# Perceiver kernel on 8 cores: the loads, the query rows and the key stores at its beginning are issued in another order and by another engine

**Profiler page.** How to read it: one execution, slowest core, us unless ns; L and a number is a source line. 1 busy time by engine, 2 the same in 40 slices (tenths; PEclk the granted TensorE clock), 3 DMA queues, 4 the chain that set the end, 5 groups by cost and what they waited for, 6 DMA issues and landing times.

```text
span 410.8 us, 7520 instructions; the slowest of 8 cores (403.3 to 410.8 us)
## 1 busy us (share of the span) xinstructions
PE 378.7 (92%) x2916; PEld 234.0 (57%) x2916; DVE 284.6 (69%) x399; ACT 210.2 (51%) x398; POOL 78.2 (19%) x102
## 2 busy tenths in 40 slices
PE   0979679999999999999999998998998999999996
PEld 0445354545555555555544485447888997974553
DVE  5259636878789999999942258997598875923331
ACT  1243234788889999989998823210303426221300
POOL 2700000232448700000000005772100005300000
PEclk9989955999999999999999999999999999999999
DMA  7578951125734399985000199400920000091000
GB/s 159 157 162 198 277 106 42 45 73 171 263 135 113 104 258 236 219 226 149 10 2 2 37 320 335 179 2 0 300 111 2 0 2 0 8 325 79 0 2 6
DMA packets 16534, 49.41 MB, mean 120 GB/s; under 512 B 3394, under 2 KB 8050, under 8 KB 15346
## 3 DMA queue, kind: packets, MB, share of 16 engines
q1 hardware_dynamic: 14276, 46.88, 39.8%
q10 hardware_dynamic: 2224, 2.07, 1.7%
HBM read 39.04 MB, written 8.22 MB: 115 GB/s over the span
## 4 chain that ended last, share of the span: by engine, by line
PE 73%; issue 10%; DVE 9%; ACT 4%; DMA 2%; POOL 1%; ACTq 1%; POOLq 0%; DVEq 0%; SPq 0%
PE ps L794 72%; DVE h_st L1426 3%; DVE ps L1420 2%; DMA ct_raw<-in_ctxT 2%; ACT probs L679 2%; PE ps L1268 1%; DVE mxp L1347 1%; DVE k_lo L1340 1%; ACTq L644 1%; POOL rstd L499 1%; PE ps L810 0%; DVE stats L1322 0%; ACT probs L683 0%; ACT xnT L604 0%; POOL qm_lo L590 0%
## 5 line engine op out<-in xcount | busy, mean ns | idle before, releaser
L1347 DVE TENSOR_REDUCE mxp<-ps 128x2 f32<-128x1024 f32 x128 | 154.6, 1224 | 25.3 <-PE ps L794 24.3
L683 ACT ACTIVATE probs<-ps 128x512 f32<-128x512 f32 x224 | 120.2, 598 | 15.5 <-PE ps L794 6.4
L794 PE MATMUL ps<-k_stack,q_stack 49*128 49x512 f32 x256 | 92.4, 472 | 5.8 <-issue 5.4
L794 PE MATMUL ps<-q_stack,k_stack 49*128 49x256 f32 x512 | 94.1, 317 | 1.2 <-ACT v_all L628 0.7
L794 PEld LDWEIGHTS ps<-q_stack,k_stack 49*128 49x128 f32 x512 | 62.6, 192 | 57.1 <-ACT probs L683 40.0
L794 PE MATMUL ps<-probs,v_all 128*17 128x256 f32 x1024 | 81.9, 392 | 1.0 <-ACT o_raw L687 0.6
L794 PEld LDWEIGHTS ps<-k_stack,q_stack 49*128 49x128 f32 x256 | 45.5, 194 | 12.9 <-issue 10.2
L499 POOL TENSOR_TENSOR rstd<-mv,minus_half 128x2 f32<-128x2 f32 x6 | 4.4, 728 | 161.6 <-DVE mv L1325 161.6
L794 PE MATMUL ps<-ct_raw,w_kv 128*128 128x512 f32 x32 | 20.0, 735 | 11.8 <-DMA ct_raw<-in_ctxT 9.7
L794 PEld LDWEIGHTS ps<-probs,v_all 128*17 128x17 f32 x1024 | 17.1, 95 | 19.4 <-ACT probs L679 1.3
L578 POOL TENSOR_TENSOR hc<-h_st,c_bc 128x256 f32<-128x256 f32 x31 | 21.9, 724 | 17.1 <-DVE h_st L1426 10.4
(11 more groups left out here) (266 smaller groups left out, 549.0 us busy)
## 6 DMA issues: line engine op xcount, KB each, us to landing
w<-in_w SPq DMA_DIRECT2D x8, 2048.0 KB, 16.0
k_stack<-k_parts SPq DMA_DIRECT2D x56, 128.0 KB, 3.2
k_stack<-k_parts SPq DMA_DIRECT2D x56, 64.0 KB, 3.5
ct_raw<-in_ctxT SPq DMA_DIRECT2D x8, 256.0 KB, 9.2
k_parts<-k_hi SPq DMA_DIRECT2D x4, 512.0 KB, 3.3
k_parts<-k_lo SPq DMA_DIRECT2D x4, 512.0 KB, 4.2
w_all<-in_packed SPq DMA_DIRECT2D x2, 1006.0 KB, 7.6
k_parts<-k_hi SPq DMA_DIRECT2D x4, 384.0 KB, 6.6
```

Source lines behind the costliest of these rows:

```text
L683: act.activation(probs[:, g % PRING, :], ps[:, score_bank(p, st, j), :], ACT.Exp, scale=SCALE).then_inc(s("p_ready"), 1)
L794: return pe.matmul(out, lhsT, rhs, start=start, stop=stop, skip_group_check=True)
L1347: dve.tensor_reduce(mxp[:, p % 2, :, qt, c:c + 1], ps[:, bank:bank + 2, :], AX.X, ALU.max).then_inc(s("mx_used"), 1)
```

**Old kernel.**

- median of 3 runs: 411.52 us
- profiled execution, its own time: 412.67 us
- profiled execution, span of the slowest core (core 0): 410.8 us
- spans of cores 1 to 7 in it: 408.7, 403.3, 407.9, 405.9, 408.3, 407.9, 403.5 us
- mean granted TensorE clock of cores 0 and 7: 0.97, 0.977
- busy, core 0: PE / DVE / ACT / POOL: 378.7 / 284.6 / 210.2 / 78.2 us
- first key matmul, core 0: 9.67 us
- query product done, q_hi copied: 17.92 to 18.52 us
- VectorE reductions of maxima (128x1024), mean of one: 1.224 us

**Computes.**

```python
x = x + _L0_xattn_ref(_layernorm(x), ctx_512, Wq, Wkv, Wo)     # x (2, 256, 256), ctx_512 (2, 4096, 128)

def _L0_xattn_ref(x, z, Wq, Wkv, Wo):                          # 16 heads of 16
    Q = (x @ Wq.T).reshape(B, xN, NUM_HEADS, HEAD_DIM)
    KV = (z @ Wkv.T).reshape(B, zN, 2, NUM_HEADS, HEAD_DIM)
    K = KV[:, :, 0]
    V = KV[:, :, 1]
    attn = jnp.einsum('bqhd,bkhd->bhqk', Q, K) * SCALE
    attn = jax.nn.softmax(attn, axis=-1)
    O = jnp.einsum('bhqk,bkhd->bqhd', attn, V).reshape(B, xN, DIM)
    return O @ Wo.T
```

**Patch.**

- SyncE loads only the key columns of pass 0's weights first (`w_kv[:, 0:P]`), then two pieces of context, the query weights, the other six pieces, and last the rest of `w_kv`. It no longer issues the ones, the low query rows or any store of keys, so its queue goes from `stack_k(0, 0..3)` to `load_k(1, c)` directly.
- GpSimd issues the ones (right after their memset), the high and low query rows of pass 0, and all stores of keys; it builds `ident_r` and the masks after that.
- TensorE first runs 10 filling matmuls, turns the normalised input, projects two pieces of keys and then the queries; before, three pieces of keys came ahead of the turn and one behind it.
- VectorE clears only pass 0's part of the row for the maxima at first, and the rest after the keys.

```diff
-            sp.dma_start(w_kv, a["wkvT"]).then_inc(s("wkv_in"), 16)
-            for n in range(NPC):
+            sp.dma_start(w_kv[:, 0:P], a["wkvT"][:, 0:P]).then_inc(s("wk0_in"), 16)
+            for n in range(2):
                 load_context(n)
-            sp.wait_ge(s("ident_ready"), 1)
-            sp.dma_start(ones_d..., f32(ones_r)).then_inc(s("ones_out"), 16)
-            sp.wait_ge(s("ones_out"), 16)
-            (the row of ones of k_stack, 2 DMAs)
-            stack_k(0, 0)
-            sp.wait_ge(s("q_lo_ready"), 1)
-            (the low query rows, 2 DMAs)
-            for c in range(1, NC):
+            sp.dma_start(w_q0, a["wqT"]...).then_inc(s("w0_in"), 16)
+            for n in range(2, NPC):
+                load_context(n)
+            sp.dma_start(w_kv[:, P:], a["wkvT"][:, P:]).then_inc(s("wkv_in"), 16)
+            for c in range(NC):
                 stack_k(0, c)
-            for c in range(NC):
-                store_k(0, c)
             for c in range(NC):
                 sp.wait_ge(s(f"k_out{c}"), 16 * 2)
                 load_k(1, c)
...
                     load_k(p + 2, c)
-                    if p == 1:
-                        store_k(1, c)
@@ gpsimd
+            def store_k(m, c):
+                first = RP if m == 0 else 0
+                for hl, part in enumerate((k_hi, k_lo)):
+                    pool.dma_start(kd[m * P + first:(m + 1) * P, hl, c * CK:(c + 1) * CK], f32(part[first:, c, :])
+                                   ).then_inc(s(f"k_out{c}"), 16)
...
             step(pool.memset(f32(ones_r), 1.0))
+            pool.dma_start(ones_d.rearrange("o (p s) -> (o p) s", s=S // DH), f32(ones_r)).then_inc(s("ones_out"), 16)
             onezero(ident, [(ALU.is_equal, 0, [[-1, P]], 1)])
             pool.sem_inc(s("ident_ready"), 1)
+            pool.wait_ge(s("ones_out"), 16)
+            (the row of ones of k_stack, 2 DMAs)
             rstd_of(0)
-            pool.wait_ge(s("ln_xn"), QT)
+            pool.wait_ge(s("q_hi_ready"), 1)
+            (the high query rows, 4 DMAs)
+            pool.wait_ge(s("q_lo_ready"), 1)
+            (the low query rows, 2 DMAs)
+            for c in range(NC):
+                pool.wait_ge(s("kl_done"), 2 * c + 2)
+                store_k(0, c)
...
                 (the split of the late keys, chunk c)
+                pool.wait_ge(s("k1_split"), 2 * c + 2)
+                store_k(1, c)
@@ scalar
-            act.dma_start(w_q0, a["wqT"]...).then_inc(s("w0_in"), 16)
...
-            k_high(0)
             xnT_copy(0, 2)
+            k_high(0)
             k_high(1)
-            k_high(2)
             act.wait_ge(s("q_ready"), 1)
             act.activation(q_hi, ...).then_inc(s("q_hi_ready"), 1)
-            act.wait_ge(s("q_hi_ready"), 1)
-            (the high query rows, 4 DMAs)
-            for i in range(3, NPC):
+            for i in range(2, NPC):
                 k_high(i)
@@ tensor
-            pe.wait_ge(s("wkv_in"), 16)
-            for i in range(3):
-                project_k(i)
             pe.wait_ge(s("ident_ready"), 1)
-            transpose_xn(0, 2, between=lambda: project_k(3))
+            keep_busy(10, 7)
+            transpose_xn(0, 2, between=first_keys)     # first_keys: wait wk0_in, project_k(0), project_k(1)
             pe.wait_ge(s("w0_in"), 16)
             (query product)
-            for i in range(4, NPC):
+            for i in range(2, NPC):
                 project_k(i)
+            pe.wait_ge(s("wkv_in"), 16)
             for v in range(EARLY_V):
                 project_v(v)
@@ vector
-                dve.memset(f32(q_stack[r:r + 1, :, :]), 0.0).then_inc(s("tiles_set"), 1)
+                dve.memset(f32(q_stack[r:r + 1, 0, :]), 0.0).then_inc(s("tiles_set"), 1)
...
             for i in range(2, NPC):
                 k_low(i)
+            for j in range(2):
+                dve.memset(f32(q_stack[r:r + 1, 1:, :]), 0.0).then_inc(s("tiles_set"), 1)
```

More of the change, by code:

```diff
@@ L372, in load_context @@
                              ).then_inc(s(f"cx_in{n}"), 16)
[L374 to L380, removed]
             def stack_k(p, c):
@@ L427, in load_fourier_tables @@
                 sp.dma_start(dft, a["dft"][0:3].rearrange("m (c p) n -> p m c n", p=P)).then_inc(s("dft_in"), 16)
-            sp.dma_start(w_kv, a["wkvT"]).then_inc(s("wkv_in"), 16)
-            for n in range(NPC):
+            sp.dma_start(w_kv[:, 0:P], a["wkvT"][:, 0:P]).then_inc(s("wk0_in"), 16)
+            for n in range(2):
                 load_context(n)
-            sp.wait_ge(s("ident_ready"), 1)
-            sp.dma_start(ones_d.rearrange("o (p s) -> (o p) s", s=S // DH), f32(ones_r)).then_inc(s("ones_out"), 16)
-            sp.wait_ge(s("ones_out"), 16)
[L436 to L439, removed]
-            stack_k(0, 0)
-            sp.wait_ge(s("q_lo_ready"), 1)
-            for j in range(2):
-                r = HP * j + ONE_ROW + 1
-                sp.dma_start(f32(q_stack[r:r + DH, 0, :]), f32(q_lo[DH * j:DH * (j + 1), 0, :])).then_inc(s("q0_in"), 16)
-            for c in range(1, NC):
+            sp.dma_start(w_q0, a["wqT"].rearrange("(c p) n -> p c n", p=P)).then_inc(s("w0_in"), 16)
+            for n in range(2, NPC):
+                load_context(n)
+            sp.dma_start(w_kv[:, P:], a["wkvT"][:, P:]).then_inc(s("wkv_in"), 16)
+            for c in range(NC):
                 stack_k(0, c)
-            for c in range(NC):
-                store_k(0, c)
             for c in range(NC):
@@ L509, in _ @@
             step(pool.memset(f32(ones_r), 1.0))
+            pool.dma_start(ones_d.rearrange("o (p s) -> (o p) s", s=S // DH), f32(ones_r)).then_inc(s("ones_out"), 16)
             onezero(ident, [(ALU.is_equal, 0, [[-1, P]], 1)])
             pool.sem_inc(s("ident_ready"), 1)
-            rstd_of(0)
-            pool.wait_ge(s("ln_xn"), QT)
+            pool.wait_ge(s("ones_out"), 16)
+            for j in range(2):
+                r = HP * j + ONE_ROW
+                pool.dma_start(f32(k_stack[r:r + 1, :, :]).rearrange("o p (i s) -> o p i s", s=S // DH),
+                               ones_d.rearrange("o (p i s) -> o p i s", p=2, s=S // DH)).then_inc(s("ones_row"), 16)
+            rstd_of(0)
+            pool.wait_ge(s("q_hi_ready"), 1)
+            for row in (0, DH):
+                for j in range(2):
+                    r = HP * j + row
+                    pool.dma_start(f32(q_stack[r:r + DH, 0, :]), f32(q_hi[DH * j:DH * (j + 1), 0, :])
+                                   ).then_inc(s("q0_in"), 16)
+            pool.wait_ge(s("q_lo_ready"), 1)
+            for j in range(2):
+                r = HP * j + ONE_ROW + 1
+                pool.dma_start(f32(q_stack[r:r + DH, 0, :]), f32(q_lo[DH * j:DH * (j + 1), 0, :])).then_inc(s("q0_in"), 16)
+            for c in range(NC):
+                pool.wait_ge(s("kl_done"), 2 * c + 2)
+                store_k(0, c)
             step(pool.memset(f32(ident_r), 1.0))
@@ L598, in _ @@
             act.dma_start(X, a["x"].rearrange("(j p) f -> p j f", p=P)).then_inc(s("x_in"), 16)
-            act.dma_start(w_q0, a["wqT"].rearrange("(c p) n -> p c n", p=P)).then_inc(s("w0_in"), 16)
             def xnT_copy(k, bank=6, out=xnT):
@@ L633, in _ @@
             act.activation(warm, v_all[:, 0, 0, DH:VW], ACT.Copy)
+            xnT_copy(0, 2)
             k_high(0)
-            xnT_copy(0, 2)
             k_high(1)
-            k_high(2)
             act.wait_ge(s("q_ready"), 1)
             act.activation(q_hi, ps[:, 0, :].rearrange("p (c q) -> p c q", c=KF), ACT.Copy).then_inc(s("q_hi_ready"), 1)
-            act.wait_ge(s("q_hi_ready"), 1)
[L641 to L645, removed]
-            for i in range(3, NPC):
+            for i in range(2, NPC):
                 k_high(i)
@@ L847, in max_half @@
                         pe.wait_ge(s("q_in"), 16 * 4)
+                        pe.wait_ge(s("tiles_set"), 5)
                     if un % (2 * QT) == 0:
@@ L947, in heads_pass, with first_keys @@
                         gather_heads(0)
-            pe.wait_ge(s("wkv_in"), 16)
-            for i in range(3):
-                project_k(i)
+            def first_keys():
+                pe.wait_ge(s("wk0_in"), 16)
+                for i in range(2):
+                    project_k(i)
             pe.wait_ge(s("ident_ready"), 1)
-            transpose_xn(0, 2, between=lambda: project_k(3))
+            keep_busy(10, 7)
+            transpose_xn(0, 2, between=first_keys)
             pe.wait_ge(s("w0_in"), 16)
@@ L975, in _ @@
                 next_scores(0, i, (1, 1 + i))
-            pe.wait_ge(s("tiles_set"), 4)
+            pe.wait_ge(s("tiles_set"), 6)
             for p in range(NP):
@@ L1000, in _ @@
             pe.wait_ge(s("ssm_constants"), 3)
-            pe.wait_ge(s("tiles_set"), 5)
+            pe.wait_ge(s("tiles_set"), 7)
             passes(ps[:, 3, 0:L], [(tap_diag[:, t, :], xpad[:, 1, t:t + L]) for t in range(TAPS)]).then_inc(s("conv_mm"), 1)
@@ L1393, in _ @@
```

(2 more changed lines are left out.)

**Forecast.** The prediction took late first maxima, TensorE's wait for pass 1's keys and the clock's fall after it as the bounds. Gains of 5 + 5.4 + 5 = 15.4 us gave 396 us, range 390 to 404.

**Outcome.** The edit hardly moved the run time (+0.49%).

The change made the kernel slightly slower: 413.75 us against 411.82 us (medians of 20 runs each), a ratio of 1.0049 with a 95% interval of 1.0032 to 1.0067. The forecast was 396 us.

A forecast was written before the change was run, and what follows sets the result against it.

The forecast's parts named there:

- the queries are ready some 4 us earlier, and so the maxima start at 22.5 us, 5 us earlier: Start of pass 0's maxima: earlier queries and key copies without ScalarE's pause move it from 27.74 us, 5 us gained.
- the 16 units take 19.6 us as before: Maxima of pass 0: the units keep their time (27.74 to 47.33 us before), set by the reductions.
- GpSimd's stores run beside the stacks, at no cost: Stores of keys, early in the kernel: issued by GpSimd, they run beside SyncE's work; no time was charged for them.
- SyncE reaches the keys of pass 1 around 30 us, and they are there before 42 us: Loads of pass 1's keys: asked for right behind the stacks instead of at 45.21 us, 5.4 us gained.
- the pause of 5.4 us ahead of pass 1 goes: TensorE's idle time from 47.33 us, waiting for pass 1's first unit: 5.44 us, predicted to vanish, 5.4 us gained.
- without idle time the clock stays up, 5 us back: After the pause: the clock mostly stays up, returning 5 us of the 7.3 us core 0 ends behind core 7.
- The way to the other side: Slow GpSimd DMA issues: query rows no earlier, pause longer, clock falls; about 415 us. Chance of slower by over 0.5%: 0.03.

**Why the prediction was wrong.**

Medians in this part are over the eight cores of one profiled execution of each kernel.

- **Step: the queries are ready some 4 us earlier, and so the maxima start at 22.5 us, 5 us earlier.** Right for one core (22.18 us) and wrong for the kernel: the median over the cores moved from 25.97 to 25.18 us, and the queries were copied at 18.1 us in the median, against 17.05 before. The gain had been read from core 0, the latest one before (27.74 us). And GpSimd now waits for the ones to land before it computes the inverse deviation of the first layernorm: on core 1 it idled 6.67 us for them and began it at 10.58 us, where before it began at 7.61 us. So the normalised input came 3 us later on that core.
- **Step: the 16 units take 19.6 us as before.** This failed by the largest size: on the slowest core they took 34.4 us (22.18 to 56.54), and in the median the maxima were done at 56.6 us instead of 45.75. TensorE waited 2.3 us for the first reduction, which stood behind two clearings of 1.55 us on VectorE that the change had moved there and that the forecast gave no price. It waited 4.0 us for the second chunk of keys. And at half clock (0.50, 1.2 GHz) one unit with its value product went every 2.7 us, against 1.5 us at full clock.
- **Step: GpSimd's stores run beside the stacks, at no cost.** This failed too. The DMA share was 1.01 from 24 to 28 us, and the transfers into the stack of keys up to 60 us, which had landed after 3.0 us in the median before (6.2 at most), took 5.6 us and up to 12.5 us. The stack of the second chunk was complete at 36.1 us instead of 28.0. With the stores held back until the stacks were in, no core waited over 1 us for them. The Trainium skill, DMA: Bandwidth & Descriptors, "Issuing engines are not separate DMA queues", says that transfers started by the scalar, sync or gpsimd engine run on the same 16 engines and interleave. The trace agrees, with 5.6 us instead of 3.0 for the transfers beside the stores. What the second queue took away is the order in which SyncE's single queue had served the stacks first.
- **Step: SyncE reaches the keys of pass 1 around 30 us, and they are there before 42 us.** This failed, and with it the 5.4 us: SyncE asked for them at 44.0 us in the median (43.6 before), and they had landed at 51.1 us (50.4 before). Their stores were no longer in the way, as those of the first chunk had landed at 28.2 us. But the 24 issues of the stacks held SyncE for 26.2 us in all instead of 15.1, while the stores were in flight, and the last of them ended at 44.0 us instead of 33.2.
- **Step: the pause of 5.4 us ahead of pass 1 goes.** It went, but only because the maxima now ended later than the keys came, and it gave nothing: the scores start 4.0 us later (59.80 against 55.77 us, medians). With the stores held back until the stacks were in and the clearings moved to the beginning, the maxima were done 13 us earlier than after the change, and TensorE then stood 8 to 11 us before pass 1's keys. In this program the first unit of pass 1 stands ahead of the first scores, so the scores can't start before those keys have been written to DRAM and read back.
- **Step: without idle time the clock stays up, 5 us back.** Half right. From the first scores to the maxima of pass 7 the cores took 146.8 us instead of 150.55, so 3.7 us came back. But the fall had only moved, into the maxima: on the slowest core the clock was 0.68 from 24 to 28 us and 0.50 from there to 48 us.
- **The way to the other side, about 415 us,** is near the measured 413.75 us, but not for its reason. It had GpSimd issue its DMAs too slowly and lengthen the pause. GpSimd issued the high query rows in 1.97 us (2.58 on ScalarE before, core 0) and the eight stores in 4.0 us (10.2 on SyncE before), and the pause went. The query rows did come no earlier (all landed at 23.8 us in the median, 22.4 before), but behind the wait for the ones and not behind slow issues. The nearness of the number is luck.

**The main cause of the measured outcome** is the DMA traffic of the first 50 us: stacks of pass 0, 3 MB of stores, then the loads of pass 1. The change gave the stores a queue of their own, where they ran against the stacks. With all stores back on SyncE behind the stacks, and all else as changed, the kernel took 0.9978 of the time before instead of 1.0049: the move of the stores cost 0.7%, about 2.9 us. All that the rest of the change brought is then 0.2%, with an interval (0.9950 to 1.0007) that includes no gain at all. Two things stood close together there: the maxima, slow behind the clearings (53.15 us), and pass 1's keys (51.5 us). With the clearings at the beginning as well, the maxima were done at 44.8 us, and the scores still started only 1.2 us earlier, behind the keys. These keys landed at 50.4 us before, 51.1 after, and in the median no earlier than 49.8 us in any kernel that stored all rows first. When 2 of the 3 MB were taken out of their way, in the kernel with late stores and early clearing, they landed at 48.1 us instead of 52.8, and the ratio went from 1.0125 to 0.9956.

What stays open: how the 0.7% of the moved stores is made up. Freeing the stacks alone didn't bring it back (stores held back on GpSimd: 1.0079). There pass 1's keys landed later than with the stores on SyncE (53.4 against 51.5 us), and TensorE waited 1.3 to 4.9 us for ScalarE's copies (0.7 to 2.2); what each of these costs wasn't measured one by one. The clearings cost the clock, but with the stores on SyncE an early clearing gave no gain (1.0012 against 0.9978; intervals overlap), as the time won went into the wait for pass 1's keys. The effect of the ones on the layernorm is read from the trace and wasn't tried alone; every kernel here but the one before has it. Why the clock is low at 250 to 260 us on some cores, and in fewer of them before, wasn't looked into.

**What to carry to other kernels.**

With the DMA engines full, as they were here (share 1.01), moving transfers to another engine's queue changed who was served first and made nothing land sooner that the kernel waited for: write down the order in which the consumers need the bytes, and keep the transfers in one queue in that order. Holding the others back in a queue of their own freed the stacks here, but by itself gained nothing. Before pricing a stall as gone, find what is next to end: here it was the round through DRAM for pass 1, and each gain ahead of it turned into a wait. Read the gain of an early step on all cores, and ask of every small operation that moves (a clearing, a wait for a row of ones) who stands behind it in that engine's queue.

**What the runs showed of the hardware.**

- Short idle times sufficed for the fall of the clock to half. With the keys in time, 2.3 us of waiting for one reduction was followed by 0.50 from 28 to 40 us (core 1, with the stores back on SyncE); with neither that wait nor one for the stacks, all cores kept 1.00 from 20 to 40 us.
- A low clock cost little where something else ended nearly as late. With the stores back on SyncE the maxima at half clock ended at 53.15 us and the passes then ran at full clock (146.8 us). With the early clearing they ended at 44.8 us at full clock, TensorE waited 5.3 to 6.5 us, and the passes took 150.45 us. The two kernels took 0.9978 and 1.0012 of the time before, with intervals that overlap.
- Four issues of 64 KB held SyncE for 11.13 us while GpSimd's stores were in flight; four such issues took 2.49 us while no store was (core 0 of the kernel that stores pass 1's rows first). So an issue that took 0.6 us alone held its engine for up to 4 us beside other transfers. ScalarE was held in the same way: with the stores held back on GpSimd its four issues of query rows took 3.8 to 8.0 us on the eight cores, against 1.9 to 4.6 us before, and its copies stood behind them. The Trainium skill, DMA: Bandwidth & Descriptors, "Queues, rings and completion order", says that each DMA engine goes round between the queues that have work for it, packet by packet. That fits the loads of pass 1, which landed 9.7 us after they were asked for beside stores in another queue (late stores and early clearing), and after 6.5 us behind stores in their own (stores on SyncE and early clearing; medians of the eight cores). The packets themselves weren't followed.
